# Mixture of experts in two of four layers: share spread placed behind the next expert's gate products, down products reordered, one residual sum moved

**Profile.** The page is one execution under the profiler, slowest core; times in us unless marked ns, Lnnn a source line. Parts: engine busy times, 40 slices in busy tenths (PEclk is TensorE's granted clock), DMA queues, the critical chain, the costliest instruction groups (busy, mean ns, idle before and its releaser), DMA issues.

```text
span 7980.3 us, 106515 instructions
## 1 busy us (share of the span) xinstructions
PE 6837.9 (86%) x36960; PEld 4034.1 (51%) x36960; DVE 4910.7 (62%) x11072; ACT 4080.9 (51%) x9454; POOL 1501.7 (19%) x884
## 2 busy tenths in 40 slices
PE   7888888889887888888888888889888997888888
PEld 4545545545544545555454555545555554444455
DVE  5556556556556787777777777754555444444455
ACT  4445435435436676766667676543344333333444
POOL 0000000000003353633335363400000000000000
PEclk9999999999998988998998899889999998999899
DMA  1000000000001010100101010010000005456655
GB/s 61 4 4 6 4 3 7 3 3 6 4 6 61 24 37 27 31 29 26 29 26 38 27 33 29 26 52 9 6 6 6 9 6 145 113 130 139 140 139 121
DMA packets 214064, 314.22 MB, mean 39 GB/s; under 512 B 10112, under 2 KB 143360, under 8 KB 211712
## 3 DMA queue, kind: packets, MB, share of 16 engines
q1 hardware_dynamic: 213520, 307.19, 14.9%
HBM read 205.17 MB, written 102.50 MB: 39 GB/s over the span
## 4 chain that ended last, share of the span: by engine, by line
PE 71%; DVE 13%; ACT 8%; issue 4%; DMA 3%; DVEq 0%; SPq 0%; another core or an unknown queue 0%; ACTq 0%
PE psum L608 13%; PE psum L1390 11%; PE psum L1054 8%; PE psum L820 7%; PE psum L788 6%; PE psum L1376 5%; PE psum L809 5%; PE psum L1067 4%; PE psum L1892 3%; ACT arena L921 3%; PE psum L768 2%; DMA x_sb<-x_mid 2%; DVE arena L872 2%; ACT arena L908 2%; PE psum L1795 1%
## 5 line engine op out<-in xcount | busy, mean ns | idle before, releaser
L921 ACT ACTIVATE arena<-arena 128x512 f32<-128x512 f32 (+3 forms) x2304 | 1390.6, 609 | 100.6 <-DVE arena L872 72.5
L1474 POOL TENSOR_TENSOR arena<-arena 128x1024 f32<-128x1024 f32 x512 | 1221.1, 2388 | 1104.3 <-DVE arena L1530 1098.6
L1530 DVE TENSOR_TENSOR_SCAN arena<-arena,psum 128x512 f32<-128x512 f32 x960 | 1161.0, 1217 | 84.7 <-PE psum L1376 23.5
L820 PE MATMUL psum<-const,arena 128*128 128x128 f32 x6912 | 1023.1, 288 | 91.4 <-ACT arena L908 77.6
L1390 PE MATMUL psum<-arena,const 128*128 128x512 f32 x2048 | 1048.8, 605 | 0.0
L820 PEld LDWEIGHTS psum<-const,arena 128*128 128x128 f32 x6912 | 772.8, 145 | 438.3 <-ACT arena L921 253.0
L1376 PEld LDWEIGHTS psum<-const,arena 128*128 128x128 f32 x3840 | 506.5, 148 | 601.5 <-issue 545.6
L788 PE MATMUL psum<-arena 32*128 32x512 f32 (+6 forms) x4608 | 631.1, 553 | 173.5 <-DVE arena L872 106.7
L872 DVE CUSTOM_DVE_ANT_0 arena<-psum,edge 128x512 f32<-128x512 f32 (+3 forms) x1280 | 606.6, 527 | 224.2 <-PE psum L788 223.7
L608 PE MATMUL psum<-arena 128*128 128x512 f32 (+6 forms) x1552 | 652.2, 568 | 89.9 <-SPq L342 34.8
L1376 PE MATMUL psum<-const,arena 128*128 128x128 f32 x3840 | 605.5, 286 | 109.8 <-ACT arena L1447 109.8
(11 more groups left out here) (195 smaller groups left out, 8639.1 us busy)
## 6 DMA issues: line engine op xcount, KB each, us to landing
arena<-bc_mid SPq DMA_DIRECT2D x272, 256.0 KB, 3.3
rel_mid<-arena SPq DMA_DIRECT2D x32, 1026.0 KB, 15.1
arena<-rel_mid SPq DMA_DIRECT2D x32, 1024.0 KB, 5.7
rel_mid<-arena SPq DMA_DIRECT2D x32, 770.0 KB, 12.0
arena<-rel_mid SPq DMA_DIRECT2D x32, 768.0 KB, 4.6
rel_mid<-arena SPq DMA_DIRECT2D x32, 514.0 KB, 10.1
arena<-rel_mid SPq DMA_DIRECT2D x32, 512.0 KB, 5.1
x_sb<-x_mid SPq DMA_DIRECT2D x27, 512.0 KB, 3.9
```

The costliest lines, as they stand in the source:

```text
L820: last = nc.tensor.transpose(ring_bank(s)[:, kb * P:(kb + 1) * P], at.t[:, (n - 1) % 2, e, kb * P:(kb + 1) * P], ident)
L921: nc.scalar.activation(strip, strip, ACT.Exp, scale=1.0 if at.mode == "decay" else -1.0, bias=at.nmx[:, 4 * (n % 2) + e:4 * (n % 2) + e + ...
L1474: nc.gpsimd.tensor_tensor(sc.hc[:, k % 4], sc.hs[:, k % 3], sc.c_all[:, k // 2 % 4].rearrange("p (o s) -> p o s", o=1).to_broadcast([P, NH ...
L1530: nc.vector.tensor_tensor_scan(sc.hs[:, k % 3, e], sc.da[:, q % 6], addend, 0.0, ALU.mult, ALU.add).then_inc(scan_done, 1)
```

**Timings so far.**

| | before |
|---|---|
| median of 3 runs | 7981.93 us |
| profiled execution, its own time | 7982.13 us |
| span of that execution | 7980.3 us |
| TensorE busy | 6837.9 us, 86% of the span |
| VectorE busy | 4910.7 us, 62% |
| ScalarE busy | 4080.9 us, 51% |
| mean granted TensorE clock | 0.929 |

**Reference program.**

```python
def _experts(x_flat, Wg, Wu, Wd):
    g = jax.nn.silu(jnp.einsum('nc,eci->nei', x_flat, Wg))
    u = jnp.einsum('nc,eci->nei', x_flat, Wu)
    return jnp.einsum('nei,eic->nec', g * u, Wd)

def _moe(...):
    ...
    comb = jnp.sum(jax.nn.one_hot(topk_i, E, dtype=xf.dtype) * topk_p[..., None], axis=1)
    routed = jnp.einsum('ne,nec->nc', comb, _experts(xf, Wg, Wu, Wd))
    return (shared + routed).reshape(b, t, c)

x = x + _attention(_rmsnorm(x, w_ln1), Wq, Wkva, Wkvb, Wo)
residual = x
xn = _rmsnorm(x, w_ln2)
x_out = _moe(xn, Wgate, expert_bias, Wg, Wu, Wd, sWg, sWu, sWd)
return residual + x_out
```

**Modification.** The share product of expert j is issued behind the gate and up products of expert j+1, and has its own semaphore, `share_ready`, for which VectorE waits before its second multiplication. The waits for `hidden_ready` before the products of an expert are as they were. The down products of the first two token groups are made over all experts but the last, then, after the last `hidden_ready`, those of the last expert. In block 0 the addition of `B.x2` to `ACC` is issued behind the norm.

```diff
         def experts_tensor(x, src, routed_here, ahead):
+            def share(j):
+                if j == x.shared and routed_here:
+                    comb_tensor(x.r, x.experts)
+                    nc.tensor.wait_ge(combt_ready, 1)
+                if j >= x.shared:
+                    nc.tensor.matmul(bank(3 * (j % 2) + 2), x.select[0:96, j - x.shared], x.r.parts[0:96],
+                                     start=True, stop=True).then_inc(share_ready, 1)
+
+            def down(i, experts):
+                for j in experts:
+                    last = nc.tensor.matmul(bank(6 + i % 2)[:, 0:D], x.hw[:, j, i * P:(i + 1) * P], x.wd[:, j],
+                                            start=j == 0, stop=j == x.n - 1)
+                if j == x.n - 1:
+                    last.then_inc(down_ready, 1)
 
             for j in range(x.n):
                 b = 3 * (j % 2)
                 if j >= 2:
                     nc.tensor.wait_ge(hidden_ready, j - 1)
                 for k, w in enumerate((x.wg, x.wu)):
                     for c in range(NC):
                         last = nc.tensor.matmul(bank(b + k), w[:, j, c], src[:, c], start=c == 0, stop=c == NC - 1)
-                if j == x.shared and routed_here:
-                    comb_tensor(x.r, x.experts)
-                    nc.tensor.wait_ge(combt_ready, 1)
-                if j >= x.shared:
-                    last = nc.tensor.matmul(bank(b + 2), x.select[0:96, j - x.shared], x.r.parts[0:96],
-                                            start=True, stop=True)
                 last.then_inc(gate_ready, 1)
+                if j >= 1:
+                    share(j - 1)
+            share(x.n - 1)
+            nc.tensor.wait_ge(hidden_ready, x.n - 1)
+            for i in range(2):
+                down(i, range(x.n - 1))
             nc.tensor.wait_ge(hidden_ready, x.n)
-            for i in range(NI):
-                if i >= 2:
-                    nc.tensor.wait_ge(down_done, i - 1)
-                for j in range(x.n):
-                    last = nc.tensor.matmul(bank(6 + i % 2)[:, 0:D], x.hw[:, j, i * P:(i + 1) * P], x.wd[:, j],
-                                            start=j == 0, stop=j == x.n - 1)
-                last.then_inc(down_ready, 1)
-                if i == 1:
-                    ahead()
+            for i in range(2):
+                down(i, (x.n - 1,))
+            ahead()
+            for i in range(2, NI):
+                nc.tensor.wait_ge(down_done, i - 1)
+                down(i, range(x.n))
...
+                    nc.vector.wait_ge(share_ready, j - x.shared + 1)
                     last = nc.vector.tensor_tensor(x.hw[:, j], x.h[:, j % 2], bank(b + 2), ALU.mult)
...
                 nc.vector.wait_ge(out_taken, NI)
-                v.step(nc.vector.tensor_tensor(ACC, ACC, B.x2, ALU.add))
                 norm_vector(0, B.x2, B.r1, B.r1t, w["ln2"])
+                nc.vector.tensor_tensor(ACC, ACC, B.x2, ALU.add)
                 softmax_router_vector(B.router, 8, 2, True, w["tri"])
```

More of the change, by code:

```diff
@@ L323, in build @@
         gate_ready = sem("gate_ready")
+        share_ready = sem("share_ready")
         silu_ready = sem("silu_ready")
```

**Predicted.** TensorE was taken to set the pace where the change acts. The new wait's +98 us, less 21 for the tail and 9 for the addition, gave +68 us, so 8050 us, range 8030 to 8078 us.

**Effect.** Slower: a run takes 1.2% more time than it did.

The changed kernel takes 8082.2 us (median of 4 runs, 8071.0 to 8085.8) against 7982.6 us before (4 runs). The ratio is 1.0122 with a 95% interval of 1.011 to 1.0135: about 100 us slower, above the forecast 8050 us and just above the top of the range, 8078 us. The profiled execution took 8081.1 us, with a span of 8079.3 us, 99.0 us more than before. In the changed kernel line 1069 makes the gate and up products, line 1053 the share, line 1058 the down products; on VectorE line 1098 is the first multiplication and line 1101 the second, which writes `hw`.

What follows compares the result with a forecast made beforehand.

Steps and rivals of the forecast that it cites:

- The new wait: In the expert loop, products of expert j wait for `hw` of expert j-2: 1.0 us per expert, 98 us added.
- The shorter tail: Ahead of the down products, TensorE's wait for the last expert's `hw` shrinks by 1.3 us a batch, 21 us in all.
- The addition: Ahead of the norm, moving the addition takes 1.14 us out of TensorE's 5.53 us wait, 9 us over 8 batches.
- The clock: At the new gaps, TensorE's clock could fall for a while and add time; no size was put into the sum.
- The strongest other side: In the loop, older work satisfies the semaphore wait, leaving only the two gains: 7952 us; faster by over 0.2% had chance 0.04.

**Why the prediction was right in its direction and too low in its sum.**

**The main cause.** Of the 99.0 us that the profiled execution grew, 84.6 lie in the experts' stretches (first gate product to first down product, 706.2 us before and 790.8 after, over the 16 batches of blocks 0 and 2), and the cause there is a wait that the change put into the loop. The experts' products wait until the `hw` of the expert two back is written, because they reuse its PSUM banks. With the share moved behind the following expert's products, that `hw` needs a share that was issued only just before the wait, so TensorE stands still once for each routed expert met in the loop: 96 times, 0.85 us idle each. When the products were made to wait for the first multiplication only, which alone reads their banks, and the three parts of the change were kept, the experts' stretch fell by 104.3 us and the kernel from 8082 to 7979 us. With the share's move alone the kernel took 8104 us; with the down products' order and the addition's move but not the share's, 7929 us. The rest of the 99.0 us is 15.8 us in the attention, where a lower clock took 25 and the moved addition gave 9 back, less 1.5 us in the other two blocks.

**The new wait, forecast at 98 us: right in its mechanism, about 9 us short.** The prediction summed 0.38 us of share, 0.69 of multiplication and 0.1 of handing over, less the 0.22 us that a share cost before, and put it at 1.0 us an expert. In the trace the multiplication starts 0.48 us after the share's start, so 0.10 us behind its end, and the products 0.06 us behind the multiplication: 1.23 us from the share's start to the next product, 1.01 more than before. The eight records of gate and up products behind a wait then take 3.70 us instead of 3.60. That is 1.11 us, as between two shares, where the steps of a whole batch average 3.65 us before and 4.77 after, and 107 us in all. The prediction had one handing over of 0.1 us, where there are two that cost 0.16, and had named the slower first product as "perhaps 0.1", of which the rounding to 1.0 left half.

**The shorter tail, forecast at 21 us: right.** TensorE's idle time ahead of the down products fell from 2.13 to 0.64 us, 24 us over 16 batches; the prediction's 1.3 us a batch left out that one share less stands between the products. Together with the wait that makes 83 us for the experts' stretch, and 84.6 us were measured. The prediction had 77.

**The addition, forecast at 9 us: right in the timeline.** The wait ahead of the norm fell from 5.53 to 4.39 us. Alone it gave 7977.1 us against 7985.0, a ratio of 0.9992 (0.9982 to 1.0001), whose interval still holds no difference.

**The clock: the step that failed.** The prediction said that the new gaps could lower TensorE's clock for a while, which would add to the time, put nothing for it into the sum, and looked for it at the gaps. The runs show it elsewhere. In block 2 the experts' stretch kept its full granted clock, 1.00, gaps and all; in block 0 it stayed at 0.91 to 0.92. But in the attention of the two blocks (all of a batch that comes before its first gate product), whose instructions are the same, TensorE was at half clock for 316 us instead of 254, and the attention took 25 us longer than before, once the addition's 9 us are allowed for. This, more than the 9 us of the wait, is what put the time above the range of 8030 to 8078 us. The Trainium skill, "TensorE: Matmul & The Clock Gate", section "Terms", prices throttled time at the share of clock pulses withheld: half of 62 us is 31 us by it, an estimate; the trace agrees in size, with 25 us in length and 29.7 us more of TensorE's busy time.

It isn't the gaps that did it. With the products waiting for the first multiplication only, so that the gaps were gone and the other parts kept, the attention was just as long, 2755.8 us against 2754.5, which cost that kernel its expected gain: 7979 us where 7950 was expected. And with 1.72 us of needless products added to each batch of the changed kernel the attention was 14.0 us shorter in the profiled execution. What sets how much of the attention falls to half clock stays open: that it hangs on the length of a batch is likely, and no run isolated it. Within one kernel, too, the same instructions take different times from batch to batch. These are two batches' attention in block 0 of the kernel without the gaps; columns are the stretch, its length, busy times with instruction counts, the granted clock, DMA share and GB/s:

```profile
1506.66:1740.06 233.40, 206.69 (x1386) 119.89 (x1386) 149.04 (x435) 128.50 (x352) 17.20 (x18) 0.97 0.02 6
...
1799.63:2038.42 238.79, 212.57 (x1386) 122.44 (x1386) 149.14 (x435) 128.44 (x352) 17.20 (x18) 0.94 0.02 5
```

The same 1386 records take 5.4 us more at 0.94 of the clock than at 0.97. The same page of the Trainium skill, "TensorE: Matmul & The Clock Gate", section "What's actually happening", says that activity is judged on a free-running schedule, so that one kernel may show another number of slow products from run to run; the spread between these batches fits that, and no run here shows the schedule itself.

**The strongest other side** was that the wait would be met by older work, since VectorE had a whole expert of slack, giving 7952 us. VectorE does have slack: it idles 3.48 us before the second multiplication. But the order of issue gives it nothing to multiply with until the share is there.

**What to carry to other kernels.**

When work is moved behind a later step on the same engine, look for every wait on that engine that asks for the moved work's result, and count the instructions left between the two: here there were none, and 0.22 us of hidden work became 1.33 us (1.23, and 0.10 in the products behind it), 96 times. A semaphore that stands for "all of expert j-2 is finished" is too coarse once its steps are pulled apart; waiting for the step that frees the banks gave 104 us back. Even so the share's move did not pay: with that wait mended the three parts together took 7979 us, and the two others alone 7929 us, with 32 us less in the experts' stretches and 20 us less in the attention. The gain of a bundle should be taken from its parts: two of the three parts alone give 0.7% (7929 us), and the third turns that into a loss of 1.2%.

**What the runs showed of the hardware.**

Changes in one part of a loop's body went with changes in the time of parts that they didn't touch, by up to 26 us in 2740, and TensorE's granted clock went with them. These are the attention's length and TensorE's time at half clock in it, in the profiled execution of each kernel. Where the addition stood in its old place, the 9.1 us of its move are taken off, so that the instructions are the same:

| kernel | attention | at half clock |
|---|---|---|
| before, less 9.1 us | 2729.6 us | 254 us |
| addition moved alone | 2732.1 us | 258 us |
| down products' order and addition, without the share's move | 2735.5 us | 276 us |
| changed, four more products a batch | 2740.4 us | 280 us |
| share's move alone, less 9.1 us | 2744.8 us | 292 us |
| changed, two more products a batch | 2748.2 us | 298 us |
| changed | 2754.5 us | 316 us |
| changed, products waiting for the first multiplication only | 2755.8 us | 325 us |

The eight kernels stand in the same order by either column. Differences of 0.1 to 0.3% between two versions of such a kernel can come from there, and a change's own worth is better read from its own stretch.

A wait costs TensorE more than its idle time: the first products behind one took 0.10 us longer (3.70 against 3.60 us for the eight records; from their start to the next share 3.53 against 3.44 us; the down products took 8.04 us for 36 records behind a wait and 7.93 without one).
